# Expert pairs taken in quads: two scatters in flight, six gather buffers, and the comparisons across a quad placed behind two gated pairs

## The chip, the cores and the metric

One Trainium2 chip, one core. The metric is the device time of one execution in microseconds, the median of several runs. Engines: TensorE (PE; PEld is its weight load), VectorE (DVE), ScalarE (ACT), GpSimd (POOL) and SyncE (SP); SP issues the plain transfers, POOL the indirect ones (gathers and scatters by row number).

## The reference, cut to what matters

A decoder layer over 16 sequences of 256 tokens: differential attention, cross attention, and a mixture of 64 experts over all 4096 tokens, in which an expert takes the first 64 tokens that choose it. The change touches the experts alone:

```python
logits = x @ router_w.T;  probs = softmax(logits)
wts, idx = top_k(probs, 8);  wts = wts / sum(wts)
xg[e, c] = x[token]                              # at most C = 64 tokens an expert
h = silu(xg[e] @ w1[e].T) * (xg[e] @ v1[e].T)    # 512 -> 192
y = h @ w2[e]                                    # 192 -> 512
out[token] += wts[token, e] * y[e, c]
...
```

A token goes to eight experts, so several experts add to one row of the output.

## The kernel before

`attention` runs first and ends near 1672 us; while it ends it picks the tokens of each expert into `found`, writes the normalised tokens and their weights to the DRAM tensor `table`, and loads the weights of the first eight expert pairs. `experts` is the rest. It works on 32 pairs: pair k is expert k on partitions 0 to 63 and expert k + 32 on 64 to 127, 64 tokens each. All order is written out by hand, engine by engine, with semaphores; a pass over pair k is, on each engine:

- POOL: `fetch(k)` (L1205) gathers the 128 token rows of pair k into one of four buffers `gx`; `add(k)` (L1213) scatters the 128 result rows of `y`, adding them to `out`. One add waits until the one before has landed (`added`), since two pairs may hold the same token. The order is `fetch(k + 4)`, `add(k)`.
- PE: `hidden_layer(k + 1)` (L1357), `turn_gated(k)` (L1364), `merge(k - 1)` (L1383), `turn_tokens(k + 2)` (L1348), `output_layer(k)` (L1374, L1376).
- ACT: `second_half(k - 1)` (L1245), `exponential(k + 1)` (L1235), `gated(k)` (L1239), `tokens(k + 2)` (L1231).
- DVE: `silu(k + 1)` (L1307 to L1318), `first_half(k - 1)` (L1324).
- SP: the load of the weights of pair k + 8 (L1197, 2304 KB) into one of eight slots, once `output_layer(k)` has ended (`y_full`).

A token that both experts of a pair hold must not be added twice in one scatter. So DVE compares the token numbers of the two halves once, at the start (L1294 to L1302): `same` marks equal ones, `merge(k)` adds the marked rows of the second half onto the first half by a matmul with `same`, and the index of such a row in the second half is moved to a spare row behind the output (`moved`, `to_idx`).

## Time and profile before

| | us |
|---|---|
| median of 3 runs | 1983.08 |
| lowest and highest | 1978.04, 1995.26 |
| the profiled execution | 1979.35 |
| its span, first to last instruction | 1977.6 |
| expert stage in it, from 1672.6 | 305.0 |

Times of a row are counted from the start of the span. The profiled execution lies 3.7 us below the median. The mean granted TensorE clock of the span is 0.959 of full speed.

### The profile page before, as it was taken

The page shows a single profiled execution, that of the slowest core. Times are in us where ns is not written, and L with a number is a line of the kernel's source. Part 1 is how long each engine was busy: PE and PEld are TensorE (multiplying, and loading weights), DVE is VectorE, ACT ScalarE, POOL GpSimd, SP SyncE. Part 2 cuts the span into 40 slices and gives each one's busy share as a digit, 9 for nine tenths or more (in the row PEclk, how much of TensorE's full clock was granted, in tenths as well). Part 3 has the DMA queues.
Part 4 walks back from the last instruction along what each step waited for, and adds up shares of the span by engine and source line. Part 5 has one row for each costly group of instructions (what it writes and reads, how often), then busy time and mean ns, then how long its engine had stood idle before and what let it go on. Part 6 is the DMA issues. An engine that isn't in the chain of part 4 may idle for free. (4 is left out here: it accounts for less than half of the span.)

```text
span 1977.6 us, 29703 instructions
## 1 busy us (share of the span) xinstructions
PE 1754.8 (89%) x8866; PEld 910.9 (46%) x8866; DVE 1312.0 (66%) x3710; ACT 827.7 (42%) x2962; POOL 708.7 (36%) x903
## 2 busy tenths in 40 slices
PE   6889998989898989898989898989899883888686
PEld 3445555555555555555555555555555442322221
DVE  3667686868686868686868686868686745433343
ACT  1445353535353535353535353535354511222121
POOL 2534343434343434343434343434342311132232
PEclk9899999999999999999999999999999896888798
DMA  4000101010101010101010101010104053799883
GB/s 172 22 11 12 45 1 54 0 54 0 54 0 54 0 54 0 54 0 54 0 54 0 54 0 54 0 54 0 44 0 188 12 213 99 253 326 321 277 267 60
DMA packets 36163, 144.40 MB, mean 73 GB/s; under 512 B 3024, under 2 KB 3280, under 8 KB 31824
## 3 DMA queue, kind: packets, MB, share of 16 engines
q1 hardware_dynamic: 28944, 125.96, 16.9%
q0 software_dynamic: 7168, 17.83, 4.3%
q8 instruction: 24, 0.39, 0.1%
q14 instruction: 27, 0.22, 0.0%
HBM read 117.29 MB, written 26.48 MB: 73 GB/s over the span
## 5 line engine op out<-in xcount | busy, mean ns | idle before, releaser
L455 ACT ACTIVATE ex<-psum,low 128x128 f32<-128x128 f32 (+1 forms) x1024 | 416.6, 421 | 459.1 <-DVE low L660 459.1
L401 POOL TENSOR_SCALAR ex<-ex,rden 128x128 f32<-128x128 f32 (+1 forms) x512 | 405.0, 807 | 512.9 <-DVE cmul L669 512.9
L904 PE MATMUL psum<-wqkv_sb,xnT 128*128 128x512 f32 x768 | 353.4, 604 | 0.8 <-issue 0.8
L660 DVE TENSOR_REDUCE low<-psum 128x2 f32<-128x256 f32 (+1 forms) x512 | 259.6, 548 | 77.5 <-PE psum L934 77.5
L904 PE MATMUL psum<-wo_sb,oT 128*128 128x512 f32 x512 | 230.7, 605 | 33.8 <-ACT pexp L495 28.9
L455 ACT ACTIVATION_READ_ACCUMULATOR ex<-psum,low 128x1 f32 x1024 | 211.2, 206 | 0.0
L904 PEld LDWEIGHTS psum<-wqkv_sb,xnT 128*128 128x128 f32 x768 | 139.8, 192 | 153.4 <-issue 153.4
L678 DVE SCALAR_TENSOR_TENSOR diff<-ex,cmul 128x128 f32<-128x128 f32 (+1 forms) x512 | 189.4, 431 | 25.4 <-POOL ex L401 25.2
L380 POOL TENSOR_SCALAR ve<-mv 128x1 f32<-128x1 f32 x96 | 25.6, 267 | 439.3 <-DVE mv L625 439.3
L904 PEld LDWEIGHTS psum<-wo_sb,oT 128*128 128x128 f32 x512 | 96.6, 194 | 146.8 <-issue 141.0
L463 ACT COPY diffT<-psum 128x384 f32<-128x384 f32 x256 | 111.8, 500 | 122.4 <-PE psum L914 122.4
L934 PE MATMUL psum<-kT,qT 32*128 32x256 f32 (+1 forms) x2048 | 138.3, 356 | 0.0
L914 PEld LDWEIGHTS psum<-tab,diff 128*128 128x128 f32 x768 | 90.8, 142 | 84.2 <-issue 55.3
L914 PE MATMUL psum<-tab,diff 128*128 128x128 f32 x768 | 109.3, 278 | 18.7 <-DVE diff L678 12.6
L1213 POOL DMA_INDIRECT out<-y,to_idx x32 | 50.7, 1584 | 194.5 <-DMA out<-y,to_idx 147.6
L904 PE MATMUL psum<-prT,vx 128*128 128x512 f32 x256 | 117.8, 604 | 0.8 <-ACT prT L473 0.8
L391 POOL TENSOR_TENSOR qk<-rope,rope 128x512 f32<-128x512 f32 (+1 forms) x96 | 104.1, 1085 | 33.3 <-DVE rope L651 33.3
L954 PE MATMUL psum<-diffT,v 128*64 128x256 f32 (+1 forms) x1024 | 114.9, 347 | 0.7 <-ACT diffT L463 0.7
L904 PE MATMUL psum<-kx,qx 128*128 128x512 f32 x256 | 115.2, 594 | 0.1
L707 DVE TENSOR_TENSOR x<-x,psum 128x512 f32<-128x512 f32 x32 | 22.0, 687 | 122.3 <-PE psum L904 122.3
L1310 DVE TENSOR_SCALAR sig<-eh 128x192 f32<-128x192 f32 x32 | 8.4, 262 | 134.3 <-ACT eh L1235 134.3
L930 PE MATMUL psum<-tri_b,ident_b 128*128 128x256 bf16 x512 | 81.0, 277 | 15.5 <-ACT ex L455 14.8
(159 smaller groups left out, 2581.4 us busy)
## 6 DMA issues: line engine op xcount, KB each, us to landing
w_slot<-wexp SPq DMA_DIRECT2D x32, 2304.0 KB, 10.7
table<-row SPq DMA_DIRECT2D x16, 576.0 KB, 2.8
xt<-x SPq DMA_DIRECT2D x16, 512.0 KB, 3.4
ct<-ctx SPq DMA_DIRECT2D x16, 512.0 KB, 3.5
x<-x SPq DMA_DIRECT2D x16, 512.0 KB, 3.4
out<-x SPq DMA_DIRECT2D x16, 512.0 KB, 2.7
wqkv_sb<-wqkv SPq DMA_DIRECT2D x3, 1024.0 KB, 8.4
wo_sb<-wo SPq DMA_DIRECT2D x1, 2048.0 KB, 14.6
```

What stands on the lines that cost most here:

```text
L391: nc.gpsimd.tensor_tensor(qk[:, k // 3, lo:lo + n], rope1[:, k % 2, 0:n], rope2[:, k % 2, 0:n], ALU.add).then_inc(rope_sum, 1)
L401: ins = nc.gpsimd.tensor_scalar(ex[:, j % 2, 2 * h, s], ex[:, j % 2, 2 * h, s], rden[:, j % 2, k:k + 1], None, ALU.mult)
L455: ins = nc.scalar.activation(ex[:, j % 2, q, s], psum[:, q, s], ACT.Exp, bias=low[:, j % 2, k:k + 1], scale=-1.0, accum_out=den[:, j % 2, ...
L463: nc.scalar.copy(diffT[:, j % 2, h, :], ps[:, 0:3 * P]).then_inc(freed, 1)
L660: ins = vec.tensor_reduce(low[:, j % 2, at:at + 2], psum[:, 2 * h:2 * h + 2, t * P:P + 2 * t * P], AX.X, ALU.min)
L678: ins = vec.scalar_tensor_tensor(out=diff[:, j % 2, h, s], in0=ex[:, j % 2, 2 * h + 1, s], scalar=cmul[:, j % 2, 2 * t + h:2 * t + h + 1], ...
L904: return nc.tensor.matmul(out_, lhsT, rhs, start=start, stop=stop)
L914: ins = nc.tensor.transpose(ps[:, n * P:(n + 1) * P], piece, ident)
L930: nc.tensor.matmul(diagonal, ident_b[:, :], tri_b[:, :, :], start=True, stop=False, skip_group_check=True)
L934: ins = nc.tensor.matmul(psum[:, q, s], qT[rows, j, t * P:(t + 1) * P], kT[rows, j // 4, 0:(t + 1) * P], start=False, stop=(t == 1), skip_ ...
L954: ins = nc.tensor.matmul(ps[h * HD:(h + 1) * HD, k * P:T], v[:, k, g * HD:(g + 1) * HD], diffT[:, j % 2, h, k * T:k * T + T - k * P], star ...
L1213: nc.gpsimd.indirect_dma_start(out=out, out_offset=bass.IndirectOffsetOnAxis(ap=to_idx[:, k:k + 1], axis=0), in_=y[k % RINGS][:, :], in_of ...
```

## The change

Two neighbouring pairs, 2q and 2q + 1, make a quad. The targets inside a quad are made different from each other, so both scatters of a quad may be in flight together: tokens of pair 2q + 1 that pair 2q also holds are compared too (`cross`, on all 128 partitions), a new matmul `across(q)` adds the marked rows of `y` of pair 2q + 1 onto the result bank of pair 2q, and their index in pair 2q + 1 goes to a spare row (256 spare rows instead of 128). POOL issues two gathers, waits for both scatters of the quad before, and issues two scatters, pair 2q + 1 first. There are six gather buffers (`AHEAD`), and the first six gathers are issued ahead of the wait for the targets. The result banks become three, the bank of the turned gate one. ACT's `second_half(k)` waits for whole quads. DVE's comparisons are split in two and moved: those inside the pairs (`inner_doubles`) behind `silu(0)`, those across (`cross_doubles`) behind `silu(1)`. `first_half` becomes `last_pair` (odd pairs) and `first_pair` (even pairs, the whole bank, once `across` has ended). At the start of the program `pr` is cleared in two rows of blocks instead of one for the spare rows.

```diff
+    RINGS, AHEAD = 4, 6
...
-    tokrow = sb("tokrow", [P, PAIRS, CAP])
-    same = sb("same", [P, PAIRS, CAP])
-    gx = [sb(f"gx{n}", [P, ROW]) for n in range(RINGS)]
+    cross = sb("cross", [P, QUADS, 2, CAP])
+    same = [sb(f"same{n}", [P, QUADS, CAP]) for n in range(2)]
+    shifted = [sb(f"shifted{n}", [P, QUADS]) for n in range(3)]
+    seen = sb("seen", [P, QUADS])
+    gx = [sb(f"gx{n}", [P, ROW]) for n in range(AHEAD)]
...
-    gate_ps = [psum[:, 4 + n, 0:2 * P] for n in range(2)]
-    y_ps = [psum[:, 6 + n, :] for n in range(2)]
+    gate_ps = psum[:, 4, 0:2 * P]
+    y_ps = [psum[:, 5 + n, :] for n in range(3)]
...
-            sp.dma_start(toks, rows_to[0:PAIRS, 0, :]).then_inc(toks_out, 16)
-            sp.wait_ge(toks_out, 16)
-            everyone = toks.rearrange("k c -> (k c)").unsqueeze(0).broadcast_to([P - CAP, PAIRS * CAP])
-            sp.dma_start(tokrow[CAP:P, :, :].rearrange("p k c -> p (k c)"), everyone).then_inc(toks_in, 16)
+            for h in range(2):
+                for pp, to in enumerate((toks[0].rearrange("(q h c) -> h q c", h=2, c=CAP), toks[1].rearrange("(h q c) -> h q c", h=2, c=CAP))):
+                    src = rows_to[h * PAIRS:(h + 1) * PAIRS, 0, :]
+                    sp.dma_start(to[h], src[pp::2, :]).then_inc(toks_out, 16)
+            sp.wait_ge(toks_out, 64)
+            sp.dma_start(cross[:, :, :, :].rearrange("p q h c -> p (q h c)"), toks[0].unsqueeze(0).broadcast_to([P, PAIRS * CAP])).then_inc(toks_in, 16)
+            sp.dma_start(same[1][CAP:P, :, :].rearrange("p q c -> p (q c)"),
+                         toks[1, 0:QUADS * CAP].unsqueeze(0).broadcast_to([P - CAP, QUADS * CAP])).then_inc(toks_in, 16)
...
+                if k >= AHEAD:
+                    pool.wait_ge(gx_turned, k - AHEAD + 1)
+                    pool.wait_ge(wcol_in, k - AHEAD + 1)
...
-            def add(k):
-                pool.wait_ge(y_in, k + 1)
-                if k:
-                    pool.wait_ge(added, 16 * k)
+                    out=gx[k % AHEAD][:, :], out_offset=None, in_=table,
+                    in_offset=bass.IndirectOffsetOnAxis(ap=from_idx[:, k:k + 1], axis=0)).then_inc(gx_in[k % AHEAD], 16)
+
+            def add(k, done):
+                pool.wait_ge(done, k // 2 + 1)
...
-            for k in range(RINGS):
+            for k in range(AHEAD):
                 fetch(k)
-            pool.wait_ge(to_in, 1)
-            for k in range(PAIRS):
-                if k + RINGS < PAIRS:
-                    fetch(k + RINGS)
-                add(k)
+            pool.wait_ge(to_in, 2)
+            for q in range(QUADS):
+                for k in (2 * q, 2 * q + 1):
+                    if k + AHEAD < PAIRS:
+                        fetch(k + AHEAD)
+                if q:
+                    pool.wait_ge(added, 32 * q)
+                add(2 * q + 1, last_in)
+                add(2 * q, first_in)
...
             def second_half(k):
                 if k >= RINGS:
-                    act.wait_ge(added, 16 * (k - RINGS + 1))
+                    act.wait_ge(added, 32 * ((k - RINGS) // 2 + 1))
...
-            dve.wait_ge(same_in, 1)
-            dve.wait_ge(toks_in, 16)
-            vec.tensor_tensor(same[late, :, :], tokrow[late, :, :], to_f[late, :].unsqueeze(2).broadcast_to([P - CAP, PAIRS, CAP]),
-                              ALU.is_equal).then_inc(same_in, 1)
-            vec.tensor_scalar(moved[late, :], to_f[late, :], -1.0, tab[late, SPCOL:SPCOL + 1], ALU.mult, ALU.add).then_inc(same_in, 1)
-            dve.wait_ge(same_in, 3)
-            vec.tensor_reduce(dup[late, :], same[late, :, :], AX.X, ALU.max).then_inc(same_in, 1)
-            dve.wait_ge(same_in, 4)
-            vec.tensor_tensor(moved[late, :], moved[late, :], dup[late, :], ALU.mult).then_inc(same_in, 1)
-            dve.wait_ge(same_in, 5)
-            vec.tensor_tensor(to_idx[late, :], to_f[late, :], moved[late, :], ALU.add).then_inc(to_in, 1)
+            def equal(dst, tokens, rows, n):
+                held_by = target[n][rows, :].unsqueeze(2).broadcast_to(list(tokens.shape))
+                return vec.tensor_tensor(dst, tokens, held_by, ALU.is_equal)
...
+            def moved_where(flags, rows, n, dst, away):
+                then_dup(vec.tensor_scalar(away[rows, :], target[n][rows, :], -1.0, tab[rows, SPCOL + n:SPCOL + n + 1], ALU.mult, ALU.add))
+                then_dup(vec.tensor_tensor(away[rows, :], away[rows, :], flags, ALU.mult))
+                return vec.tensor_tensor(dst, target[n][rows, :], away[rows, :], ALU.add)
...
-            def first_half(k):
+            def last_pair(k):
+
                 dve.wait_ge(merged, k + 1)
-                vec.tensor_copy(y[k % RINGS][0:CAP, :], y_ps[k % 2][0:CAP, :]).then_inc(y_in, 1)
+                vec.tensor_copy(y[k % RINGS][0:CAP, :], y_ps[k % 3][0:CAP, :]).then_inc(last_in, 1)
+
+            def first_pair(q):
+
+                k = 2 * q
+                dve.wait_ge(crossed, q + 1)
+                vec.tensor_copy(y[k % RINGS][:, :], y_ps[k % 3]).then_inc(first_in, 1)
+
+            def inner_doubles():
+
+                dve.wait_ge(same_in, 1)
+                dve.wait_ge(toks_in, 32)
+                vec.tensor_copy(index[0][0:CAP, :], target[0][0:CAP, :])
+                equal(same[0][late, :, :], cross[late, :, 0, :], late, 0).then_inc(cross_in, 1)
+                equal(same[1][late, :, :], same[1][late, :, :], late, 1).then_inc(cross_in, 1)
+                dve.wait_ge(cross_in, 2)
+                then_dup(vec.tensor_reduce(dup[late, 0:QUADS], same[0][late, :, :], AX.X, ALU.max))
+                then_dup(vec.tensor_reduce(dup[late, QUADS:PAIRS], same[1][late, :, :], AX.X, ALU.max))
+                moved_where(dup[late, 0:QUADS], late, 0, index[0][late, :], shifted[0]).then_inc(to_in, 1)
+                then_dup(moved_where(dup[late, QUADS:PAIRS], late, 1, target[1][late, :], shifted[1]))
+
+            def cross_doubles():
+
+                everyone = cross[:, :, :, :].rearrange("p q h c -> p q (h c)")
+                equal(everyone, everyone, slice(0, P), 1).then_inc(cross_in, 1)
+                dve.wait_ge(cross_in, 3)
+                then_dup(vec.tensor_reduce(seen[:, :], everyone, AX.X, ALU.max))
+                moved_where(seen[:, :], slice(0, P), 1, index[1][:, :], shifted[2]).then_inc(to_in, 1)
 
             silu(0)
+            inner_doubles()
+            silu(1)
+            cross_doubles()
             for k in range(PAIRS):
-                if k + 1 < PAIRS:
+                if k >= 3 and k % 2:
+                    first_pair((k - 3) // 2)
+                if k and k + 1 < PAIRS:
                     silu(k + 1)
-                if k:
-                    first_half(k - 1)
-            first_half(PAIRS - 1)
+                if k and (k - 1) % 2:
+                    last_pair(k - 1)
+            last_pair(PAIRS - 1)
+            first_pair(QUADS - 1)
...
-                if k >= 2:
-                    pe.wait_ge(y_in, k - 1)
+                if k >= 3:
+                    pe.wait_ge((first_in, last_in)[(k - 3) % 2], (k - 3) // 2 + 1)
...
             def merge(k):
-                if k == 0:
-                    pe.wait_ge(same_in, 2)
-                mm(y_ps[k % 2][0:CAP, :], same[CAP:P, k, :], y[k % RINGS][CAP:P, :], start=False, stop=True,
+                if k < 2:
+                    pe.wait_ge(cross_in, k + 1)
+                mm(y_ps[k % 3][0:CAP, :], same[k % 2][CAP:P, k // 2, :], y[k % RINGS][CAP:P, :], start=False, stop=True,
                    skip_group_check=True).then_inc(merged, 1)
+
+            def across(q):
+
+                k = 2 * q
+                if q == 0:
+                    pe.wait_ge(cross_in, 3)
+                pe.wait_ge(last_in, q + 1)
+                mm(y_ps[k % 3], cross[:, q, :, :].rearrange("p h c -> p (h c)"), y[(k + 1) % RINGS][:, :], start=False, stop=True,
+                   skip_group_check=True).then_inc(crossed, 1)
...
+                if k and (k - 1) % 2:
+                    across((k - 1) // 2)
             merge(PAIRS - 1)
+            across(QUADS - 1)
```

POOL from the first gather of the experts on, before (`gx<-table` is a gather, `out<-y` a scatter):

```order
258 L1205 DMA gx<-table,from_idx 128x576 [waits from_in]
259 L1205 DMA gx<-table,from_idx 128x576 x3
260 L1205 DMA gx<-table,from_idx 128x576 [waits wcol_in,gx_turned,to_in]
261 L1213 DMA out<-y,to_idx 4224x512 [waits y_in]
262 L1205 DMA gx<-table,from_idx 128x576 [waits wcol_in,gx_turned]
263 L1213 DMA out<-y,to_idx 4224x512 [waits added,y_in]
```

And with the change, the same place:

```order
258 L1216 DMA gx<-table,from_idx 128x576 [waits from_in]
259 L1216 DMA gx<-table,from_idx 128x576 x5
260 L1216 DMA gx<-table,from_idx 128x576 [waits wcol_in,gx_turned,to_in]
261 L1216 DMA gx<-table,from_idx 128x576 [waits wcol_in,gx_turned]
262 L1222 DMA out<-y,to_idx 4352x512 [waits last_in]
263 L1222 DMA out<-y,to_idx 4352x512 [waits first_in]
264 L1216 DMA gx<-table,from_idx 128x576 [waits wcol_in,gx_turned] x2
265 L1222 DMA out<-y,to_idx 4352x512 [waits last_in,added]
```

Gathers and scatters now go in twos, one wait for `added` stands ahead of each two scatters, and six gathers instead of four stand ahead of the wait for `to_in`.

DVE behind the copies of the targets, before (`eh` is the exponential that `silu` waits for):

```order
1016 L1294 TENSOR_TENSOR same<-tokrow,to_f 64x2048 [waits toks_in,same_in]
1017 L1296 TENSOR_SCALAR moved<-to_f,tab 64x32
1018 L1298 TENSOR_REDUCE dup<-same 64x32 [waits same_in]
1019 L1300 TENSOR_TENSOR moved<-moved,dup 64x32 [waits same_in]
1020 L1302 TENSOR_TENSOR to_idx<-to_f,moved 64x32 [waits same_in]
1021 L1307 COPY wcol<-gx 64x1 [waits gx_in0]
1022 L1308 COPY wcol<-gx 64x1
1023 L1310 TENSOR_SCALAR sig<-eh 128x192 [waits eh_in]
```

With the change this place begins with `silu(0)`; behind its last step stands the comparison inside the pairs, and behind that of `silu(1)` the one across, which begins so:

```order
1040 L1337 SCALAR_TENSOR_TENSOR g<-psum,wcol,sig 128x64
1041 L1309 TENSOR_TENSOR cross<-cross,to_f 128x2048
1042 L1370 TENSOR_REDUCE seen<-cross 128x16 [waits cross_in]
1043 L1319 TENSOR_SCALAR shifted<-to_f,tab 128x16 [waits inner_in]
1044 L1320 TENSOR_TENSOR shifted<-shifted,seen 128x16 [waits inner_in]
1045 L1321 TENSOR_TENSOR to_idx<-to_f,shifted 128x16 [waits inner_in]
1046 L1326 COPY wcol<-gx 64x1 [waits gx_in2]
```

The five steps of before become one group of nine smaller steps and a copy and one of five full ones, each between two `silu`.

PE in passes 2 and 3, with the change (before, the same rows stand without L1445, at other lines):

```order
382 L1429 MATMUL psum<-w_slot_51,gT 64x512 x2
383 L1445 MATMUL psum<-y,cross 128x512
384 L1410 MATMUL psum<-w_slot_53,gxT 64x384 x8
385 L1417 MATMUL psum<-tab,g 128x128 x2
386 L1436 MATMUL psum<-y,same 64x512
```

One product across stands behind the output layer of every second pass.

## Rows read from the trace of the kernel before

**Rows 1.** The page's part 4, the chain that ended last, by line.
```profile
DMA out<-y,to_idx 6%; DMA gx<-table,from_idx 3%; PE psum L1357 2%; PE psum L1374 1%; PE psum L1376 1%; PE psum L1348 0%; POOL out L1213 0%; DVE gate L1312 0%; PE psum L1383 0%; DVE g L1318 0%; DVE y L1324 0%; DVE sig L1314 0%; PE psum L1364 0%; ACT eh L1235 0%; DVE sig L1310 0%
```

**Rows 2.** The instructions of line 1197, the weight loads; first and last start.
```profile
L1197 SPq DMA_DIRECT2D w_slot<-wexp x24: 327/328/374, 1696.1 to 1908.3; - x24
...
DMA to landing us min/median/max: 9.2/10.5/11.6
```

**Rows 3.** Windows: length, busy us of each engine, granted clock, DMA share, GB/s.
```profile
1696.10:1908.30 212.20, 171.62 (x738) 56.16 (x740) 78.89 (x188) 42.95 (x92) 56.78 (x44) 0.87 0.90 311
1908.30:1959.20 50.90, 49.80 (x232) 16.09 (x232) 24.11 (x55) 13.44 (x29) 17.61 (x13) 1.00 0.55 128
```

**Rows 4.** The same view, one pair of the last eight.
```profile
1929.12:1935.82 6.70, 6.70 (x35) 2.26 (x33) 3.38 (x9) 1.87 (x4) 2.58 (x2) 1.00 0.60 113
```

**Rows 5.** Waits from 1696.1 to 1908.3: us in total, times, longest.
```profile
POOL out L1213 <- DMA out<-y,to_idx: 122.6, 19, 11.8
...
PE psum L1348 <- DMA gx<-table,from_idx: 40.5, 8, 7.5
```

**Rows 6.** Timeline of POOL: start, us, then the idle time before.
```profile
1702.86 1.64 POOL L1213 DMA_INDIRECT out<-y,to_idx  x1 [14.35 <-DVE wcol L1308]
...
1716.40 0.99 POOL L1205 DMA_INDIRECT gx<-table,from_idx  x1 [0.30 <-issue]
...
1822.75 1.59 POOL L1213 DMA_INDIRECT out<-y,to_idx  x1 [8.20 <-DMA out<-y,to_idx]
```

**Rows 7.** The chain that ended last, between the first two scatters.
```profile
1713.76 0.55 issue
...
1714.32 0.19 issue
```

**Rows 8.** The instructions of line 1213, the scatters.
```profile
DMA to landing us min/median/max: 4.7/6.6/13.9
```

**Rows 9.** DMA from 1696.1 to 1908.3: packets, MB, share of 16 engines; issues, median landing.
```profile
q1 hardware_dynamic: 3264, 53.68, 64.1%
q0 software_dynamic: 4885, 12.13, 25.4%
...
out<-y,to_idx POOLq DMA_INDIRECT x22, 7.2
```

**Rows 10.** Timeline of PE in the first passes.
```profile
1698.76 0.44 PE L1364 MATMUL psum<-tab,g 128*128 128x128 f32 x2
...
1702.72 2.80 PE L1357 MATMUL psum<-w_slot,gxT 128*64 128x384 f32 x16
...
1716.51 1.11 PE L1348 MATMUL psum<-tab,gx 128*128 128x128 f32 x4 [2.92 <-DMA gx<-table,from_idx]
```

**Rows 11.** Timeline of DVE, the comparisons and the first two silu.
```profile
1681.21 2.29 DVE L1294 TENSOR_TENSOR same<-tokrow,to_f 64x2048 f32<-64x2048 f32 x1 [5.18 <-DMA tokrow<-toks]
1683.42 0.24 DVE L1296 TENSOR_SCALAR moved<-to_f,tab 64x32 f32<-64x32 f32 x1
1683.69 2.28 DVE L1298 TENSOR_REDUCE dup<-same 64x32 f32<-64x2048 f32 x1
...
1689.53 0.26 DVE L1310 TENSOR_SCALAR sig<-eh 128x192 f32<-128x192 f32 x1 [2.77 <-ACT eh L1235]
...
1691.67 0.61 DVE L1318 SCALAR_TENSOR_TENSOR g<-psum,wcol,sig 128x192 f32<-128x192 f32 x2
...
1695.73 0.61 DVE L1318 SCALAR_TENSOR_TENSOR g<-psum,wcol,sig 128x192 f32<-128x192 f32 x2
```

**Rows 12.** Groups by line, 1639 to 1646.6: busy us, mean ns of one.
```profile
L904 PE MATMUL psum<-prT,vx 128*128 128x512 f32 x16 | 7.1, 597 | 0.8 <-ACT prT L473 0.8
```

**Rows 13.** Timeline of the tail.
```profile
1961.06 0.68 DVE L1324 COPY y<-psum 64x512 f32<-64x512 f32 x1 [3.14 <-PE psum L1383]
...
1967.18 1.55 POOL L1213 DMA_INDIRECT out<-y,to_idx  x1 [3.99 <-DMA out<-y,to_idx]
```

**Rows 14.** Timeline of POOL at the start of the program.
```profile
8.06 0.24 POOL L380 TENSOR_SCALAR ve<-mv 128x1 f32<-128x1 f32 x1 [6.46 <-DVE mv L625]
```

More of the change, by code:

```diff
@@ L30 @@
 PAIRS = EXPERTS // 2
+QUADS = PAIRS // 2
+SPARES = 2 * P
 LAMBDA_INIT = 0.8 - 0.6 * math.exp(0.0)
@@ L298, in _ @@
         sp.wait_ge(zeroed, 3)
-        sp.dma_start(out[TOKENS:TOKENS + 2 * CAP, :], pr[:, 0, :]).then_inc(spare_done, 16)
+        spare_rows = out[TOKENS:TOKENS + SPARES, :].rearrange("(n p) d -> p n d", p=P)
+        sp.dma_start(spare_rows, pr[:, 0:2, :]).then_inc(spare_done, 16)
         def weights(n):
@@ L1175, in experts @@
     toks_out, toks_in, same_in, to_in = sem("toks_out"), sem("toks_in"), sem("same_in"), sem("to_in")
-    gx_in = [sem(f"gx_in{n}") for n in range(RINGS)]
+    gx_in = [sem(f"gx_in{n}") for n in range(AHEAD)]
     added, gx_turned, gxT_in, wcol_in = sem("added"), sem("gx_turned"), sem("gxT_in"), sem("wcol_in")
     hidden, eh_in, g_in, g_turned, gT_in = (sem(n) for n in ("hidden", "eh_in", "g_in", "g_turned", "gT_in"))
-    y_full, y_second, merged, y_in = (sem(n) for n in ("y_full", "y_second", "merged", "y_in"))
+    y_full, y_second, merged, crossed = (sem(n) for n in ("y_full", "y_second", "merged", "crossed"))
+    first_in, last_in = sem("first_in"), sem("last_in")
+    inner_in, cross_in = sem("inner_in"), sem("cross_in")
     moe_step = sem("moe_step")
@@ L1296, in _ @@
[L1296 to L1302 removed]
+            target = [to_f[:, :].rearrange("p (q n) -> p n q", n=2)[:, n, :] for n in range(2)]
@@ new lines, in _, with then_dup @@
+            index = [to_idx[:, :].rearrange("p (q n) -> p n q", n=2)[:, n, :] for n in range(2)]
+            def equal(dst, tokens, rows, n):
+                held_by = target[n][rows, :].unsqueeze(2).broadcast_to(list(tokens.shape))
+                return vec.tensor_tensor(dst, tokens, held_by, ALU.is_equal)
+            step = [0]
+            def then_dup(ins):
+                step[0] += 1
+                ins.then_inc(inner_in, 1)
+                dve.wait_ge(inner_in, step[0])
+            def moved_where(flags, rows, n, dst, away):
+                then_dup(vec.tensor_scalar(away[rows, :], target[n][rows, :], -1.0, tab[rows, SPCOL + n:SPCOL + n + 1], ALU.mult, ALU.add))
+                then_dup(vec.tensor_tensor(away[rows, :], away[rows, :], flags, ALU.mult))
+                return vec.tensor_tensor(dst, target[n][rows, :], away[rows, :], ALU.add)
@@ L1421, in constants @@
     tabs[PAIRS:EXPERTS, SPARE:SPARE + CAP] += CAP
-    tabs[:, SPCOL] = TOKENS + np.arange(P)
+    tabs[1:EXPERTS:2, SPARE:SPARE + CAP] += P
+    for n in range(2):
+        tabs[:, SPCOL + n] = TOKENS + n * P + np.arange(P)
     return tabs
@@ L1472 @@
     args = [nc.dram_tensor(k, v.shape, FP32, kind="ExternalInput").ap() for k, v in arrays.items()]
[L1473 removed]
+    out = nc.dram_tensor("out", (TOKENS + SPARES, D), FP32, kind="ExternalOutput").ap()
     table = nc.dram_tensor("table", (TOKENS, ROW), FP32, kind="Internal").ap()
[L1475 removed]
+    toks = nc.dram_tensor("toks", (2, PAIRS * CAP), FP32, kind="Internal").ap()
     build(nc, *args, out, table, toks)
```

32 lines of the change are left out of this document (12 added, 20 removed).

## The prediction

> **What bounds the kernel now.** I read the chain of work that ended last first: of the expert stage, nearly all is transfers, and the scatter (`out<-y`) leads with 6% of the span, the gather (`gx<-table`) follows with 3% [rows 1]. The attention stage ahead of it is not touched by the change apart from two details at its start (below), so I cut the expert stage into stretches by the one event that paces the weights: `y_full(k)` releases the load of expert pair k+8. The first such load is issued at 1696.1 and the last, for pair 31, at 1908.3 [rows 2], so y_full(0) and y_full(23) lie there. The windows between these marks [rows 3] give three regimes. From 1696.1 to 1908.3 the 16 DMA engines are busy 0.90 of the time and TensorE has 171.6 of 212.2 us; 23 pairs pass, 9.23 us each. From 1908.3 to 1959.2 TensorE is busy 49.8 of 50.9 us: eight pairs at its own pace, 6.70 us in a typical pair, all of it busy [rows 4]. The tail runs from there to the end of the span, 18.4 us.
>
> What sets 9.23 in the long stretch? The waits of that window [rows 5] show GpSimd held 122.6 us by scatters that had not landed, 19 times, and TensorE held 40.5 us by gathers. It is one loop: line 1213 waits for the scatter before it, and the next gather is issued behind line 1213. From the scatter at 1702.86 to the one at 1822.75 there are 13 links in 119.9 us, 9.22 each [rows 6], and the chain shows what a link is: 0.55 + 0.19 us to get the instruction going, the rest runs from issue to landing [rows 7]. So a mean landing is 9.22 - 0.74 = 8.48 us. A scatter lands in 4.7 us at best, 13.9 at worst [rows 8]: I read the 3.8 us between 4.7 and 8.48 as the mean toll of sharing the engines with weight loads.
>
> There is a second bound close behind. In the long stretch the weights took 64.1% of the engines' time and gathers and scatters 25.4% [rows 9], that is 136.0 + 53.9 = 190 us of 212.2. This work does not shrink: the same bytes move. 190 / 23 = 8.26 us a pair is the floor while weights stream, above TensorE's 6.70. The weights themselves land in 9.2 to 11.6 us [rows 2] and are asked for eight pairs ahead, some 74 us at 9.23, so they hold nobody; that they stay ahead is an assumption of this floor.
>
> **The change part by part.** *Two scatters in flight.* GpSimd now issues both scatters of a quad behind one wait, then two gathers. A link covers two pairs: 0.74 us, the first issue of 1.59 with 0.3 between instructions [rows 6], then the second scatter's landing, in front of which one scatter and one gather more than before have to move. Their own engine time is 53.9 / 22 = 2.45 us (22 scatters were issued in that stretch [rows 9]); the toll for them lies between nothing (weights drained) and 13.9 - 4.7 = 9.2 us. So a quad takes 0.74 + 1.59 + 0.3 + 8.48 + 2.45 = 13.6 us plus 0 to 9.2: 6.8 to 11.4 us a pair. I take the mean toll that the single scatter pays now, 3.8, as the nearest row: 17.4 us, 8.7 a pair. That lies above the floor of 8.26, so the chain still bounds, by little. The long stretch becomes 23 x 8.7 = 200 us: **-12 us** (bounds -22 at the floor, +50 at 11.4).
>
> *Who else waits for the scatters.* ScalarE's copy `second_half(k)` now needs both scatters of the quad two before, since there are still four y buffers; behind that copy in its queue stand the exponential of pair k+1 and the gated copy of pair k, so TensorE would stop soon. From the issue behind `first_pair(q)` to the merge that needs that copy there are two pairs and a hidden layer of 2.80 us [rows 10], less about 1.5 for the copies at both ends: 2 x 7.15 + 2.8 - 1.5 = 15.6 us (7.15 is 6.70 and half a product across, below). The second scatter of the sum above lands in 8.48 + 2.45 + 3.8 = 14.7: just in time on the mean, late in the bad ones. This is in the pace above, and it is the place where a loss would show.
>
> *Six gather buffers.* Gathers 4 and 5 are issued at once (0.99 us each [rows 6]) instead of behind the wait for targets and the first scatter. That removes the wait of 2.92 us at 1716.51 [rows 10]. Later gathers are asked for three pairs ahead of use instead of two, so the 40.5 us of gather waits turn into waits of the same loop elsewhere; I book only the first.
>
> *Comparisons later.* Before, the comparison of 2.29 us and its reduction of 2.28 run ahead of `silu(0)`, which waits for its exponential until 1689.53 anyway [rows 11]: free. Now the comparison within pairs (two halves, 2.29 + 2.28, one copy and six small steps at 0.24 or a little less, about 6.0 us) stands between `silu(0)` and `silu(1)`, and the one across (2.29 + 2.28 + 3 x 0.2 = 5.2 us, on all partitions) between `silu(1)` and `silu(2)`. `silu(0)` ends at 1691.67 + 0.61 = 1692.3, 2.75 after its first step, so `silu(1)` starts at 1698.3 and its result comes at 1701.1, not at 1695.73 + 0.61 = 1696.3; TensorE needs it at 1698.76 [rows 10]: 2.3 us lost. `silu(2)` then ends near 1709.1 (1701.1, 5.2, and 2.8 of its own), where TensorE would come at 1698.76 + 6.70 + 2.3 = 1707.8: 1.3 more. GpSimd's gather 6 waits for the same step, until 1706.5, ahead of its slot in the old order, 1716.40 [rows 6]: free. Lost 3.6, less the 2.9 of gather 5, plus the first product across: **+2 us** (0 to 4.5; the loads that come later then run into the next ones).
>
> *The product across.* One 128 x 128 x 512 matmul a quad. Sixteen instructions of this shape take 7.1 us busy [rows 12]; a product is two of them, 0.89 us; by the mean of one, 597 ns with its filling, 1.19. I take 0.9. In the long stretch TensorE has spare time; in the last eight pairs it has none: four quads, **+3.6 us** (3.6 to 4.8). It needs `last_pair` of the same pass, which ends before the output layer does.
>
> *Tail.* Now scatter 31 waits for scatter 30 and goes at 1967.18, though its data were ready at 1961.06 + 0.68 [rows 13]. With the change scatter 31 can go after that copy, scatter 30 after the product across and its copy, 0.9 us (1.8 if the granted clock has fallen to its lower level) and 0.68 later, about 1964.6: **-2.6 us** (0 to -4).
>
> *Nothing.* The doubled clearing of `pr` at the start of the program lies on GpSimd in front of an idle stretch of 6.46 us [rows 14]. SyncE issues four small stores of targets and two broadcasts in place of one and one, before it has a weight load to issue, and VectorE reads them some 11 us later than before (1692.3, not 1681.21 [rows 11]); the extra half megabyte moves while the engines have little else, before the first load at 1696.1. One gate bank instead of two and three y banks change no wait that ends last: `turn_gated(k)` already follows the output layer of pair k-1.
>
> Sum: -12 + 2 + 3.6 - 2.6 = **-9 us**. Against the profiled execution of 1979.35 us (span 1977.6) that is 1970.3; the median of the three runs is 3.7 above that execution, which gives 1974. I name **1972**.
>
> **The rivals.** *A, the floor is reached (chance 0.23).* For it: with two scatters and two gathers queued, GpSimd's ring is seldom empty, and 22 us of engine time lie idle now. Against: the weights are asked for by TensorE's progress, in bursts. The long stretch is 190 us: -22 + 2 + 3.6 - 2.6 = -19, or -21 if the start costs nothing: 1958 to 1964.
>
> *B, the second scatter costs what it saves (0.19).* The engines serve the same packets, and at 0.90 busy a longer queue only waits longer. Pace 9.23 stays: +2 + 3.6 - 2.6 = +3, 1982 to 1986.
>
> *C, slower (0.09).* Both scatters pay the full toll, ScalarE's copy stops for them, and TensorE stops behind it. It costs over 1% when a pair takes more than 9.96 us (212.2 + 16.8 over 23), that is when the second scatter's toll exceeds 6.4 us; halfway to the upper bound, at 10.3, it gives +25 + 3, about 2008. For it: landings of 13.9 occur. Against: at 10.3 the engines would be busy 0.8, and a drained weight queue takes no toll. The Trainium skill (same page, section "Queues, rings and completion order") says that an engine takes a whole packet of several descriptors from one ring before it turns to the next. By that rule a second scatter would wait for weights a second time, which is this rival; the spread from 4.7 to 13.9 us fits it, but the rows don't show the order within an engine.
>
> *D, the floor falls (0.07).* If gathers and scatters are served ahead of weights, TensorE runs at its own 7.15 a pair on the eight slots that are full at the start, and the weights catch up in the last pairs: 23 x 7.15 = 164 us, -48 + 2 + 3.6 - 2.6 = -45, 1934. For it: up to seven loads of 136.0 / 23 = 5.9 us may lag. Against: the toll of 3.8 us says that scatters wait for weights, not the other way round.
>
> **How the numbers follow.** The forecast (a pace of 8.4 to 9.1) has 0.42. A measurement of this kernel can tell about 1%, 20 us, from no change. A gain of over 20 us is D and, of A, the part with a free start, about half: 0.19. A loss of over 20 us is C, 0.09. The rest, 0.72, lies within. The range runs from the fast end of A, less a little for weights that lag by one load (5.9 us), to B by the median with the upper price of the start and the product: 1953 to 1991. It leaves out C and D, 0.16, and the edges.
>
> **What would show it.** In the changed profile the last weight load should be issued near 1898, with the engines 0.94 busy up to there; scatters should start in pairs every 17 us with landings of 10 to 15; ScalarE's y copy may wait for scatters in some quads, TensorE for gathers seldom; TensorE's last eight pairs should take 54 us; the last scatter should start three us sooner after the last merge. I am wrong if weights hold TensorE (then the loads are late, and the floor is another), if scatters start every 19 us or more, or if the last load is issued before 1890.

## The result: faster by 1.4%, and the profile after

The changed kernel took 1957.45 us (median of 4 runs, 1952.55 to 1962.56) beside 1981.14 us for the kernel before on the same chip (median of 4). The ratio is 0.9857, 95% interval 0.9816 to 0.9898 (the two medians alone give 0.988); a second comparison on another occasion (e11) gave 0.9863, 0.9835 to 0.9892. The medians lie 24 and 26 us apart where I had named 9.

The profiled execution after took 1962.56 us, the slowest of its four, with a span of 1960.8. In it the attention stage, which the change hardly touches, ended some 6 us later than in the profiled execution before. So all profiles are compared here by **the stage**: from the first TensorE instruction of the expert stage, the transposition of `rowf`, to the end of the span. First that row of before, then that of after (start, us, engine, line):

```profile
1674.26 0.37 PE L1339 MATMUL psum<-tab,rowf 64*128 64x64 f32 x1 [12.50 <-DVE rowf L1277]
```

```profile
1680.55 0.37 PE L1392 MATMUL psum<-tab,rowf 64*128 64x64 f32 x1 [12.49 <-DVE rowf L1290]
```

The stage took 1977.6 - 1674.26 = 303.3 us before and 1960.8 - 1680.55 = 280.3 after: -23.1, near the 23.7 between the medians. It falls into the pieces of the prediction by the weight loads (line 1208 now), and the windows show engines and clock in them (columns as in [rows 3]):

```profile
L1208 SPq DMA_DIRECT2D w_slot<-wexp x24: 327/328/352, 1699.5 to 1890.3; - x24
...
DMA to landing us min/median/max: 8.4/11.4/12.9
```

```profile
1699.50:1890.30 190.80, 172.69 (x760) 56.58 (x761) 92.42 (x207) 42.40 (x92) 58.98 (x46) 0.96 0.96 346
1715.50:1890.20 174.70, 162.56 (x730) 53.63 (x729) 77.17 (x181) 40.55 (x88) 57.34 (x45) 0.98 1.01 364
1699.50:1715.50 16.00, 10.03 (x34) 2.85 (x33) 15.25 (x27) 1.85 (x4) 1.64 (x2) 0.68 0.43 153
...
1890.30:1960.80 70.50, 56.54 (x244) 17.78 (x242) 25.93 (x57) 13.91 (x30) 17.69 (x12) 0.91 0.45 96
```

The long stretch y_full(0) to y_full(23) fell from 212.2 us [rows 2] to 190.8: **-21.4**. Within it the first pair alone takes 16.0 us; from y_full(1) on, 22 pairs take 174.7, 7.94 each against 9.23, with the engines full at 1.01 (0.90 before [rows 3]) and the granted clock at 0.98 (0.87). The start up to y_full(0) is 18.9 us instead of 21.8, **-2.9**; the rest behind the last load is 70.5 instead of 69.3, **+1.2**.

The waits from 1715.5 to 1890.2 (us in total, times, longest) answer to [rows 5]:

```profile
POOL out L1222 <- DMA out<-y,to_idx: 70.3, 5, 15.5
...
ACT y L1258 <- DMA out<-y,to_idx: 36.7, 5, 8.9
POOL out L1222 <- DVE y L1344: 35.9, 6, 8.4
...
PE psum L1436 <- ACT y L1258: 12.1, 5, 4.0
```

TensorE's 40.5 us of waits for gathers are gone altogether. GpSimd waits for scatters 5 times here, 19 times before. What TensorE still waits for, 12.1 us, is a merge whose y half ScalarE could not copy, because both scatters of the quad two before had not landed. GpSimd's timeline (start, us, idle before) shows how the quads run:

```profile
1742.15 1.62 POOL L1222 DMA_INDIRECT out<-y,to_idx  x1 [13.71 <-DMA out<-y,to_idx]
...
1753.50 1.62 POOL L1222 DMA_INDIRECT out<-y,to_idx  x1 [5.25 <-DVE y L1344]
1755.42 1.57 POOL L1222 DMA_INDIRECT out<-y,to_idx  x1 [0.30 <-issue]
...
1773.30 1.62 POOL L1222 DMA_INDIRECT out<-y,to_idx  x1 [13.70 <-DMA out<-y,to_idx]
...
1784.64 1.63 POOL L1222 DMA_INDIRECT out<-y,to_idx  x1 [5.23 <-DVE y L1344]
```

They alternate: 19.8 us from the add at 1753.50 to the next, held by landings, then 11.3, held only by the data of the last pair. Two quads take 31.1 us, 15.6 a quad. The chain of waits shows the slow link: the second scatter of 1755.42 lands after 17.61 us and sets ScalarE's copy free, which sets the merge free.

```profile
1755.42 17.61 DMA out<-y,to_idx
1773.03 0.02 issue
1773.05 0.59 ACT y L1258
1773.64 0.04 issue
1773.68 1.07 PE psum L1436 x2
```

At the start TensorE waited less for the first gather than before (the row of before, then that of after):

```profile
1681.97 1.09 PE L1348 MATMUL psum<-tab,gx 128*128 128x128 f32 x4 [6.37 <-DMA gx<-table,from_idx]
```

```profile
1686.17 1.08 PE L1401 MATMUL psum<-tab,gx 128*128 128x128 f32 x4 [4.28 <-DMA gx<-table,from_idx]
```

Then VectorE, done with the gating of pair 0 (the first row below), stood 3.04 us waiting for the broadcast of targets, and TensorE 5.97 us for the gating of pair 1 behind the comparisons. After that wait it ran at the lower of its two clock levels, 1.2 GHz (granted clock 0.51 from 1708.1 to 1715.5; 1.97 us for a merge that takes 1.07 elsewhere):

```profile
1695.01 0.61 DVE L1337 SCALAR_TENSOR_TENSOR g<-psum,wcol,sig 128x192 f32<-128x192 f32 x2
1698.66 0.17 DVE L1356 CAST to_idx<-to_f 64x16 int32<-64x16 f32 x1 [3.04 <-DMA same<-toks]
```

```profile
1708.13 0.69 PE L1417 MATMUL psum<-tab,g 128*128 128x128 f32 x2 [5.97 <-DVE g L1337]
1708.75 1.97 PE L1436 MATMUL psum<-y,same 64*64 64x512 f32 x2
```

At the end the last scatter goes 3.7 us after the copy of pair 31 begins, where before it was 6.1 [rows 13]:

```profile
1946.32 0.68 DVE L1344 COPY y<-psum 64x512 f32<-64x512 f32 x1 [4.35 <-PE psum L1436]
```

```profile
1950.00 1.55 POOL L1222 DMA_INDIRECT out<-y,to_idx  x1 [0.30 <-issue]
```

### The profile page after: what moved, and what is told of

It is laid out like the page before. It is cut to its first block and busy times, and to the rows that moved or that the text cites. A ratio compares the mean times of both kernels' runs of the same rounds, so it can differ in the third digit from the quotient of the medians.

```text
span 1960.8 us, 29766 instructions
## 1 busy us (share of the span) xinstructions
PE 1767.4 (90%) x8898; PEld 916.3 (47%) x8898; DVE 1319.7 (67%) x3721; ACT 827.1 (42%) x2962; POOL 709.1 (36%) x903
## 5 line engine op out<-in xcount | busy, mean ns | idle before, releaser
L681 DVE SCALAR_TENSOR_TENSOR diff<-ex,cmul 128x128 f32<-128x128 f32 (+1 forms) x512 | 189.4, 431 | 25.4 <-POOL ex L404 25.3
L917 PE MATMUL psum<-tab,diff 128*128 128x128 f32 x768 | 110.6, 280 | 18.6 <-DVE diff L681 12.6
L937 PEld LDWEIGHTS psum<-kT,qT 32*128 32x128 f32 x2048 | 78.4, 188 | 31.1 <-issue 31.1
```

What stands on the lines that cost most here:

```text
L681: ins = vec.scalar_tensor_tensor(out=diff[:, j % 2, h, s], in0=ex[:, j % 2, 2 * h + 1, s], scalar=cmul[:, j % 2, 2 * t + h:2 * t + h + 1], ...
L917: ins = nc.tensor.transpose(ps[:, n * P:(n + 1) * P], piece, ident)
L937: ins = nc.tensor.matmul(psum[:, q, s], qT[rows, j, t * P:(t + 1) * P], kT[rows, j // 4, 0:(t + 1) * P], start=False, stop=(t == 1), skip_ ...
```

## Experiments

Theory S was the prediction's own: the second scatter in flight makes the gain. Rival G: the gathers do, since with six buffers they no longer come late behind a scatter's wait. Rival J: neither does much alone. Later came theory F: once the gathers are early, the work of the DMA engines is the floor. All ratios are to runs of the kernel before on the same chip as the run; "stage" and "long" (y_full(0) to y_full(23)) are us of one profiled execution, and "a pair" is "long" over 23. The two profiled executions of the changed kernel (changed and e11) differ by 2.8 us in the stage, so a difference of that size says nothing; the one of e1 was 4.6 us faster than the median of its runs.

| kernel | ratio, 95% interval | stage | long | a pair |
|---|---|---|---|---|
| before | 1 | 303.3 | 212.2 | 9.23 |
| changed | 0.9857, 0.9816 to 0.9898 | 280.3 | 190.8 | 8.30 |
| e1 six gather buffers alone | 0.9904, 0.9870 to 0.9937 | 283.1 | 182.2 | 7.92 |
| e2 changed, four gather buffers | 1.0033, 1.0007 to 1.0058 | 312.7 | 213.6 | 9.29 |
| e3 changed, one in flight | 1.0020, 0.9994 to 1.0046 | 313.8 | 218.4 | 9.50 |
| e4 later comparisons | 0.9843, 0.9804 to 0.9882 | 276.5 | 185.2 | 8.05 |
| e5 half weights | 0.9772, 0.9741 to 0.9804 | 262.2 | 172.1 | 7.48 |
| e6 six y | 0.9831, 0.9799 to 0.9862 | 277.5 | 187.6 | 8.16 |
| e7 apart | 0.9872, 0.9840 to 0.9904 | 278.1 | 186.4 | 8.10 |
| e8 apart, six y | 0.9815, 0.9784 to 0.9846 | 272.6 | 183.0 | 7.96 |
| e9 gathers earlier | 0.9941, 0.9918 to 0.9963 | 293.0 | 201.8 | 8.77 |
| e10 six gather buffers, six y | 0.9937, 0.9914 to 0.9960 | 295.4 | 195.2 | 8.49 |
| e11 changed again | 0.9863, 0.9835 to 0.9892 | 277.5 | 187.4 | 8.15 |
| e12 apart, six y again | 0.9824, 0.9795 to 0.9853 | 269.6 | 179.4 | 7.80 |

### e1: six gather buffers alone

```diff
-    RINGS = 4
+    RINGS, AHEAD = 4, 6
...
-    gx = [sb(f"gx{n}", [P, ROW]) for n in range(RINGS)]
+    gx = [sb(f"gx{n}", [P, ROW]) for n in range(AHEAD)]
...
-                if k + RINGS < PAIRS:
-                    fetch(k + RINGS)
+                if k + AHEAD < PAIRS:
+                    fetch(k + AHEAD)
                 add(k)
...
```

> The kernel before with six buffers for gathered rows and nothing else changed: one scatter in flight, comparisons where they were. Theory S (the gain is the second scatter in flight): the queue of GpSimd still pays one landing of a scatter per pair, so the pace stays at the 9.2 us a pair of the kernel before, and what TensorE waited for gathers (40.5 us, 8 times) comes back as ScalarE or TensorE waiting behind scatters: 0.995 to 1.005 of the kernel before. Rival G (the gain is the gathers, which no longer stand behind a scatter's wait): those 40.5 us go, at least 15 of them for good, and the time is 0.988 to 0.992. Rival J (both parts are needed, neither does much alone): 0.995 to 1.005 here as with S, and e2 tells S from J.

0.9904: G's numbers, and S and J fall here. The long stretch is 182.2 us, shorter than the changed kernel's. Load row, windows, and the waits from 1690 to 1910:

```profile
L1197 SPq DMA_DIRECT2D w_slot<-wexp x24: 327/328/374, 1701.6 to 1883.8; - x24
```

```profile
1701.60:1883.80 182.20, 161.88 (x738) 53.25 (x740) 78.36 (x187) 41.55 (x92) 51.62 (x40) 0.95 0.98 355
1883.80:1963.10 79.30, 50.94 (x234) 16.24 (x234) 24.98 (x58) 13.80 (x30) 23.82 (x17) 0.85 0.48 98
```

```profile
POOL out L1213 <- DMA out<-y,to_idx: 133.1, 23, 11.9
...
ACT y L1245 <- DMA out<-y,to_idx: 90.6, 20, 8.6
...
PE psum L1383 <- ACT y L1245: 16.5, 15, 4.8
...
PE psum L1348 <- DMA gx<-table,from_idx: 6.4, 7, 1.8
```

TensorE's waits for gathers fall from 40.5 to 6.4 us and the clock rises from 0.87 to 0.95. Of the 30.0 us that the long stretch loses, 20.3 are idle time of TensorE (40.6 before, 20.3 here); in the other 9.7 it gets through the same 738 instructions faster (171.6 and 161.9 us busy), at the higher clock. But GpSimd still waits for nearly every scatter (23 times), and ScalarE for 20 of them. The scatters fall behind: number 23 is issued at 1907.8, 24.0 us after y_full(23), against 11.6 before. That lag is paid behind the last load: 79.3 us there, 69.3 before.

### e2: the changed kernel with four gather buffers

```diff
-    RINGS, AHEAD = 4, 6
+    RINGS, AHEAD = 4, 4
```

> The changed kernel with four buffers for gathered rows in place of six: quads, two scatters in flight and the comparisons as changed. Theory S: nearly all of the gain stays, 0.985 to 0.990 of the kernel before. Rival G: the gain goes, 0.995 to 1.005. Rival J: the gathers of the next quad are issued only behind the two adds of the last one and TensorE waits for them again, once a quad and some 3 us each (landing 11.1 us against the 7 us until they are wanted), 16 x 3 = 48 us of waits of which part hides: 0.993 to 1.012.

1.0033, as G and J expected. The quads with two scatters in flight gain nothing without the six buffers; S falls a second time. The waits from 1690 to 1910 show why:

```profile
POOL out L1222 <- DVE y L1344: 58.6, 7, 8.8
POOL out L1222 <- DMA out<-y,to_idx: 43.3, 4, 13.4
...
PE psum L1401 <- DMA gx<-table,from_idx: 33.1, 5, 8.2
```

GpSimd waits for scatters only 4 times, as it was meant to, and TensorE is held by gathers as in the kernel before: two gathers are now issued together behind both adds. So this run moves the gathers too, and is not the second scatter by itself.

### e3: the changed kernel with one scatter in flight

```diff
                 add(2 * q + 1, last_in)
+                pool.wait_ge(added, 32 * q + 16)
                 add(2 * q, first_in)
```

> The changed kernel with one wait more: the second scatter of a quad is issued only when the first has landed. Theory S and rival J: two landings in series in each quad, at least 1.6 + 6.4 + 1.6 + 6.4 = 16 us and as long as 18.5 (twice the 9.23 of the kernel before) against the 15.6 us measured, and the waits of ScalarE for scatters grow: pace 8.6 to 9.3 us a pair, 0.993 to 1.003 of the kernel before. Rival G: 0.985 to 0.990 as the changed kernel, since the six buffers are still there.

1.0020, as S and J expected of it, and G falls here; the pace of 9.50 lies above the 8.6 to 9.3 of S and J. Six buffers in quads gain nothing without the second scatter in flight. From 1690 to 1910 ScalarE and TensorE are held by scatters, no longer by gathers:

```profile
POOL out L1222 <- DMA out<-y,to_idx: 120.8, 18, 10.9
ACT y L1259 <- DMA out<-y,to_idx: 69.6, 8, 12.2
PE psum L1437 <- ACT y L1259: 30.5, 6, 7.2
```

Together e1 to e3 give the account by the stage: six buffers alone 303.3 to 283.1 (-20.2), the rest of the change without them +9.4, both -23.1. By the ratios, which rest on all runs, the buffers alone give 1.0% and the whole change 1.4%, with intervals that overlap: what the quads add to the buffers lies at the edge of what these runs can tell. Inside the quads with six buffers the second scatter in flight is worth 313.8 - 280.3 = 33.5 us; but most of that repairs what the order by quads costs, since pair by pair one in flight does nearly as well (283.1). So J holds within the quads, where each part needs the other, and not for the buffers themselves.

### e4 and e7: the comparisons moved

```diff
             silu(0)
-            inner_doubles()
             silu(1)
+            inner_doubles()
+            silu(2)
             cross_doubles()
             for k in range(PAIRS):
...
-                if k and k + 1 < PAIRS:
+                if k > 1 and k + 1 < PAIRS:
                     silu(k + 1)
```

> The changed kernel with the comparisons within the pairs behind the gating of pair 1 and those across the quads behind the gating of pair 2. Theory: of the start, TensorE's wait of 5.97 us for the gating of pair 1 and the half-clocked stretch behind it (some 3.5 us more) are lost only because the copy of the target rows lands at 1698.6 and stands ahead of that gating; with the gating first, TensorE waits 1 to 2 us there and about as much at pair 2: 4 to 6 us sooner than the changed kernel, 0.982 to 0.984 of the kernel before. Rival: the DMA engines, full from 1718 to 1870, or the first scatters, which start no sooner, take it back: 0.985 to 0.987 as the changed kernel.

0.9843 with an interval that holds both expectations; stage -3.8, little more than the 2.8 between two executions of the changed kernel. The wait for the gating of pair 1 is gone, and a new one of 4.91 us stands at the first product across:

```profile
1713.81 2.04 PE L1446 MATMUL psum<-y,cross 128*128 128x512 f32 x2 [4.91 <-DVE y L1344]
```

So e7 splits the comparison across; the first step leaves `cross_doubles`, and the copy of pair 1 and the gating of pair 3 come ahead of the rest:

```diff
...
             silu(2)
-            cross_doubles()
+            equal(everyone, everyone, slice(0, P), 1).then_inc(cross_in, 1)
+            last_pair(1)
+            silu(3)
+            cross_doubles()
...
```

> The kernel of the later comparisons once more taken apart: only the comparison across the quads stands behind the gating of pair 2, then the copy of pair 1 that the product across waits for, then the gating of pair 3, and the rest of the comparisons across behind that. Theory: the wait of 4.91 us of the first product across and the half clock behind it (2.04 for 1.06 and 4.51 for 2.80, 2.7 us) go: 5 to 8 us sooner than with the later comparisons, 0.980 to 0.982 of the kernel before. Rival F: the engines are full from the first loads on and the start is no bound any more: 0.984 as with the later comparisons.

0.9872: the rival's side. TensorE's start is now without a gap, the first product across included:

```profile
1707.01 0.44 PE L1421 MATMUL psum<-tab,g 128*128 128x128 f32 x2 [0.20 <-DVE g L1337]
...
1710.98 1.13 PE L1449 MATMUL psum<-y,cross 128*128 128x512 f32 x2
```

and the stage is still 278.1, between the changed kernel's 277.5 (e11) and 280.3. TensorE's waits for ScalarE's copy between 1690 and 1910 are longer (17.0 us; 12.1 in the changed kernel, 10.7 in e11), by about as much as the wait of 5.97 us that is gone:

```profile
ACT y L1258 <- DMA out<-y,to_idx: 59.2, 10, 14.4
...
PE psum L1440 <- ACT y L1258: 17.0, 6, 9.4
```

### e5: half the bytes of the weights

```diff
-                sp.dma_start(w_slot[k % SLOTS][:, :], wexp[k]).then_inc(w_in[k % SLOTS], 16)
+                sp.dma_start(w_slot[k % SLOTS][:, 0:WPAIR // 2], wexp[k][:, 0:WPAIR // 2]).then_inc(w_in[k % SLOTS], 16)
```

> The changed kernel with half the bytes of each weight load of pairs 8 to 31; the other half of a slot keeps older weights, so the output is left wrong, and TensorE, the gathers and the scatters do the same work. Theory F (with six buffers the DMA engines' own work is the floor, 1.01 busy at 7.94 us a pair): their work falls by about 70 us, to 0.65 busy, scatters land in under 10 us, ScalarE's y copy no longer waits, and the pace falls to TensorE's own, 6.70 and half a product across of 1.06, 7.2 to 7.4 us a pair: 12 to 16 us sooner than the changed kernel, 0.977 to 0.980 of the kernel before. Rival H (the pace of 7.94 is TensorE's and ScalarE's, and the engines are full only because weights run ahead): 7.8 to 8.0 us a pair, 0.985 to 0.987 as the changed kernel.

0.9772: F, and H falls. The stage loses 18.1 us against the changed kernel, and TensorE is busy 169.0 of 172.1 us (windows; then the scatters' landings):

```profile
1696.30:1868.40 172.10, 168.99 (x760) 55.83 (x762) 88.73 (x205) 43.03 (x92) 58.99 (x46) 0.98 0.77 230
```

```profile
DMA to landing us min/median/max: 4.6/6.1/7.3
```

No scatter lands later than 7.3 us, against up to 19.4 in the changed kernel. The pace is 7.48, or 7.35 without TensorE's one wait of 3.1 us at the start. The busy share fell only to 0.77, not to the 0.65 expected.

### e6, e8 and e12: six y buffers

```diff
-    RINGS, AHEAD = 4, 6
+    RINGS, AHEAD = 6, 6
...
-    y = [sb(f"y{n}", [P, D]) for n in range(RINGS)]
+    y = [sb(f"y{n}", [P, D]) for n in range(4)] + [place.at(f"y{n}", [P, D], 7 * SLOT_BYTES + 2048 * (n - 4)) for n in range(4, RINGS)]
```

> The changed kernel with six y buffers in place of four (the two new ones lie in a part of the slab that is free by then). Theory: of the 7.94 us a pair, 12.1 us in 22 pairs are TensorE behind ScalarE's copy, which waits for both scatters of the quad two before; with six buffers it waits for the quad three before, and the pace falls to 7.4: 8 to 12 us sooner than the changed kernel, 0.980 to 0.982 of the kernel before. Rival F: the engines are full, so the weights hold TensorE instead, or the scatters lag and are paid for behind the last pair, as with six gather buffers alone: 0.984 to 0.987.

0.9831, between the two, with an interval that reaches into both: not told apart by the time. TensorE's waits behind ScalarE are gone, and from 1690 to 1910 it waits for gathers, which stand behind GpSimd's waits for scatters:

```profile
POOL out L1222 <- DMA out<-y,to_idx: 96.4, 10, 15.5
...
PE psum L1401 <- DMA gx<-table,from_idx: 9.5, 2, 6.9
```

Then e8 takes the y buffers of e6 and the order of e7 together:

> Both together, six y buffers and the comparisons apart. If both theories hold the two gains add up: 0.975 to 0.978 of the kernel before. If the engines' work is the floor, no more than the better of the two: 0.980 to 0.984.

0.9815, no more than the floor allows by that text; the added gains of 0.975 to 0.978 did not come.

The same kernel once more is e12, beside the changed kernel (e11):

> The kernel with six y buffers and the comparisons apart once more, beside the changed kernel: if it beats it, 0.978 to 0.983 of the kernel before and 4 to 10 us under the changed kernel on the same chip; if the engines' work takes it all back, within 2 us of it.

0.9824, and 1947.80 us against 1956.96 (e11) on the same chip: 9.2 us under the changed kernel, the first of the two expectations. The intervals overlap a little; e8's median was 8.9 under the first one of the changed kernel, though those two were not run beside each other. It is the fastest version that keeps the whole computation.

> The changed kernel itself, on the chip of e9, e10 and e12, as the measure for them: 0.984 to 0.988 of the kernel before.

0.9863, as expected.

### e9: gathers one scatter earlier, four buffers

```diff
+            fetch(RINGS)
             for k in range(PAIRS):
-                if k + RINGS < PAIRS:
-                    fetch(k + RINGS)
+                if k + RINGS + 1 < PAIRS:
+                    fetch(k + RINGS + 1)
                 add(k)
```

> The kernel before with its four buffers for gathered rows, and GpSimd's gather of pair k + 5 in place of k + 4 ahead of the scatter of pair k, so that each gather stands one scatter earlier in the queue; nothing else is changed. Theory G (a gather that stands behind a scatter's wait is what held the kernel before, and the buffer was free long before): most of what six buffers alone gave comes without them, 0.988 to 0.994 of the kernel before, and TensorE's 40.5 us of waits for gathers fall under 20. Rival K (it is the third and fourth buffer more that count, since a gather lands in up to 16 us): 0.997 to 1.003.

0.9941, stage -10.3: half of what six buffers gave, at no memory, and just outside G's range. TensorE's waits for gathers fell only to 31.5 us (9 times), not under 20. So a place earlier in the queue counts, and as e1 gains more, the second place that more buffers give counts too; K falls as it was put.

### e10: six gather buffers and six y, pair by pair

The edit is that of e1 with the six y buffers of e6, on the kernel before.

> The kernel before with six buffers for gathered rows and six y buffers; one scatter in flight, pair by pair, comparisons where they were. Theory L (with one in flight the chain of scatters is the bound next to the engines' work: with six buffers alone it ran three pairs behind TensorE at the end of the loads and cost some 9 us there): the second two y buffers only let it lag by two pairs more; 0.988 to 0.992 of the kernel before, as six gather buffers alone. Rival M (ScalarE's copy, 16.5 us of TensorE's time, is the bound, and the scatters need no second one in flight): 0.980 to 0.984.

0.9937, stage 295.4: M falls, and the time is a little above L's range. ScalarE is no longer held, and TensorE waits for the gathers that stand behind the scatters in GpSimd's queue instead. That the scatters lag by two pairs more, as L had it, does not show: number 23 is issued 23.3 us after y_full(23), 24.0 in e1. The waits from 1690 to 1910:

```profile
POOL out L1213 <- DMA out<-y,to_idx: 139.9, 21, 12.4
...
PE psum L1348 <- DMA gx<-table,from_idx: 31.8, 10, 7.5
```

Here the second scatter in flight has its use: with six y buffers the order by quads gives 277.5 (e6), pair by pair 295.4, and the intervals of the ratios (0.9799 to 0.9862, 0.9914 to 0.9960) lie apart.

## Why the prediction was wrong

The value lies in the range, the size does not: -9 us forecast, -23.1 by the stage. It came out at the fast edge of rival A (1958 to 1964), which had 0.23. That the engines would be full was A's reason and holds (1.01), but A had it from two scatters in flight, and e1 comes to 0.98 with one. Of my own signs of being wrong one is met: the last load should not be issued before 1890, and its 1890.3 is 1884.0 when counted as in the profile before, whose stage began 6.3 us earlier.

**The step that failed** is the paragraph on the six gather buffers: "the 40.5 us of gather waits turn into waits of the same loop elsewhere; I book only the first." e1 makes that change alone and gains 20.2 us of the stage. The cause lies in how I read the loop. I put all of 9.22 us a link down to the landing of scatters, because GpSimd's waits ended there, and TensorE's 40.5 us at gathers [rows 5] down to the same thing. They were a price of their own: a gather issued behind a scatter's wait was late for TensorE, and the clock fell in the stretch (0.87 [rows 3], 0.95 in e1). Neither was in the sum. Why the single scatters also followed each other sooner in e1 (number 23 is issued 245.6 us into the stage before, 227.8 in e1) stays open: the engines were busier there, 0.98. So 3.8 us as the toll that a scatter pays for the weights was no fixed price.

**Two scatters in flight: -12** (17.4 us a quad). The long stretch gave -21.4 at 15.6 a quad in the steady part, but not by this step: the quads without the buffers give +9.4 in the stage (e2). What they do beside the buffers is to take away the lag at the end (70.5 us behind the last load, 79.3 in e1). The landings of 10 to 15 us every 17 us that I expected are 17.6 to 19.4 in every other quad and short in the others. The estimate from the fixed cost of about 2.0 us in the Trainium skill ("DMA: Bandwidth & Descriptors", section "Anatomy of one DMA") was 7.85 us a pair, and 7.94 was measured; but links of 19.8 and 11.3 are not two transfers that share a receipt, so the agreement is luck. That section does not say what two transfers in flight share. Behind the last load they did run side by side here: from 1911 on, scatters issued 1.9 us apart landed in 4.6 to 5.3 us each, as single ones did before (4.7 to 5.0). While weights streamed, the second took up to 19.4.

**The floor of 8.26.** Right that it is close and in the nature of the bound (e5: with fewer bytes the pace falls to 7.48; e7: a start without a gap is paid back in waits for scatters), too high in size: 7.94 in the changed kernel's steady part at 1.01 busy, 7.80 in e12. I divided the busy time of before, 190 us, by 23, as if the same work always took the same engine time. In the long stretch after, the weights took 134.5 us of it (70.5%; 136.0 before), the gathers and scatters 48.5 for 11.80 MB (25.4%; 53.9 for 12.13 MB before). And it binds by another way than I thought of: no wait of TensorE for a weight load shows in any of these windows. The full engines let the scatters land late, and those hold ScalarE, or the gathers behind them; in e5, with 0.77 busy and landings of 7.3 us at most, TensorE runs at its own pace.

**ScalarE's copy** as "the place where a loss would show": right. It is the only thing that TensorE waits for in the steady part, 12.1 us, in every other quad.

**The start: +2.** Mis-sized, though the broadcast of targets came when I had assumed. It landed 18.1 us into the stage (1698.6), and the 1692.3 of the prediction is 18.0 into the stage before; the ten steps and a copy behind it took 6.3 us for 6.0, and the gating of pair 1 was there 27.5 us into the stage for 26.8. What I had not booked is that TensorE waited 4.28 us for the first gather instead of 6.37, so that y_full(0) came 2.9 us sooner and TensorE stood 5.97 us at the gating where I had 2.3; and some 3.4 us more went at the lower clock. Together y_full(1) came 35.0 us into the stage, 28.5 before. Taking the wait away (e7) gained nothing that stands out from the two executions of the changed kernel, and its waits for scatters are longer. All profiles with the four stores ahead of the broadcast show 18.9 to 20.0 us up to y_full(0), those with the old start (before, e1, e9, e10) 21.6 to 21.8.

**The last eight pairs, +3.6, and the tail, -2.6.** Right: +1.2 measured for the sum of +1.0; a product across took 1.06 us, and the last scatter followed its copy by 3.7 us instead of 6.1.

**The other rivals.** B fell, the pace did not stay; but it is what e2 shows without the six buffers (9.29 a pair). C's price, a second scatter that pays the toll again, is there in landings of 17.6 us, in every other quad only; the packet order that the Trainium skill gives (same page, section "Queues, rings and completion order") fits that, and the rows still don't show the order within an engine. D fell with the engines full at 7.94, above TensorE's own 7.35 (e5).

## What to carry to other kernels

When two kinds of transfer share one issuing queue, price the waits of each consumer apart: here the scatters filled the queue's waits, and the gathers behind them cost more. Try the small part of a change alone: two more buffers gave 1.0% of the 1.4% (20 of 23 us by the profiles), and asking for each gather one scatter earlier (e9) 0.6% without any memory. Once the DMA engines are full, time saved at the start or by one more buffer partly comes back as another wait, so read their busy share before pricing a gain upstream of them.

## What the runs showed that I had not expected

Two scatters in flight do not land at an even pace: the second of a pair mostly takes 17.6 to 19.4 us in one quad (15.6 to 18.6 in e11), and in the next both have mostly landed before the data of the following quad are there; no single scatter of the kernel before took more than 13.9 [rows 8]. Half the bytes of a weight load are not half the engine time: 0.77 busy at 230 GB/s in e5, against 0.96 at 346 in the changed kernel, so the rate while busy fell from 360 to 299 GB/s. The weights' queue alone shows it: 27.13 MB in 47.4% of 172.1 us (81.6 us of the engines' time), against 54.17 MB in 70.5% of 190.8 (134.5).
